# Row maxima of masked attention scores: the mask penalty added by TensorE in PSUM instead of by VectorE in the reduction

## The chip, the core and the metric

The kernel runs on one core of one Trainium2 chip. The metric is the device time of one execution in microseconds. The time before is the median of three runs; one further execution was profiled, and all durations, starts and waits below come from that one.

## The reference, cut to what matters

A gated block with cross attention and a quantised feed-forward product, for 16 batches of 112 query rows, 375 keys, width 256 and 16 heads of 16 columns:

```python
qh = _split_heads(q @ Wq.T + bq)          # q = layernorm(x)
kh = _split_heads(k @ Wq.T + bq)          # k = v = ctx
vh = _split_heads(v @ Wq.T + bq)
scores = jnp.einsum('bhqd,bhkd->bhqk', qh, kh) / jnp.sqrt(jnp.float32(DK))
scores = jnp.where(mask == 0, jnp.float32(-1000000000.0), scores)
p_attn = jax.nn.softmax(scores, axis=-1)
x = jnp.einsum('bhqk,bhkd->bhqd', p_attn, vh)
...
x = x + jnp.tanh(g_xattn[0]) * attention(layernorm(x), ctx)
x = x + jnp.tanh(g_ffn[0]) * int8_product(layernorm(x), rhs)
```

The mask (16 x 1 x 112 x 375, int32) is all ones in the inputs that are timed. The kernel must still treat any mask rightly.

## The kernel before, in words

All five engines run one hand-written order. A period `t` has 12 units `u`. In period t the attention of batch t runs, while the stages ahead of it run for batches t+1 to t+3 and those behind it for t-1 and t-2. Periods go from -3 to 17; `PERIODS`, `JOBS` and `ROW_HEADS` fix which engine does what in which unit, and each engine's program is written in that order, with semaphores between them.

The scores are computed twice. The **row scores** (`row_scores`, queries on the partitions, 112 x 375 in PSUM) only serve the maximum of each row; VectorE takes it (`max_of_row`, L701 to L712). The operands are float32 numbers split into bf16 parts, and lie stacked in `q_stack` and `k_stack` (96 rows). Three PSUM banks (NR = 3) hold row scores; TensorE waits on `s_max` for a bank. Sixteen heads per batch are spread over the units by `ROW_HEADS` = (1, 2, 1, 2, 1, 1, 1, 2, 1, 2, 1, 1), one period ahead of their use. After eight heads GpSimd splits the maxima into three bf16 parts (`split_max`, L952 to L965); TensorE transposes them (`max_transpose`, L387, jobs "m0" in unit 8 and "m1" in unit 2 of the next period), ScalarE copies them out (L611), and a DMA in SP's queue (`max_rows`, L292) puts them as three more rows into `q_stack`. The **transposed scores** (`scores_t`, keys on the partitions) then come out with the maximum already subtracted; ScalarE takes the exponential (L556), and `pv` multiplies by v.

The mask becomes `penalty` (0 or -2^100, bf16, `make_penalties`, L746, four batches at a time). `sum_penalties` on TensorE and `lowest_penalty` on VectorE (L752) find out by period 1 whether anything is masked at all; TensorE reads the flag ahead of period 2 (`FIRST_BRANCHED`). There are two programs for TensorE: with `masked` true, `scores_t` adds the penalty by a matmul against the identity; periods -3 to 1 always run it, and the later periods run it only where something is masked. With the inputs here the unmasked one runs from period 2 on. VectorE has a single program; it adds the penalty in every reduction. Jobs on TensorE share two PSUM banks in turn (`job_ps`), so a job also waits until the job two before it has been read; in period 1 "k0" so follows "ot".

GpSimd has one queue: per period `split_max` of heads 8 to 15, `k_rest`, `q_rest`, rstd of x, `k_low`, `q_low`, `split_max` of heads 0 to 7, `add_bo`, `k_rest`, `add_up`, and at the end of a period rstd of x1 (L985, L988), `k_low` (L935) and `quant_scale` (L994 to L1004), which waits for `centre` on VectorE (L796, L797). SP has one queue as well: in period 0, behind `max_rows(1, 0)`, it issues two mask loads (`MASK_LOADS`) and the FFN weights (L326 to L328). VectorE quantises the weight (`ffn_weight`, L833 to L849, unit 9 of period 0), and TensorE transposes it (L485, unit 0 of period 1).

Of the kernel before, what the change touches and what calls it, by code (L numbers as in the profile page):

```python
# [28 lines left out]
BF16 = mybir.dt.bfloat16  # L29
I32 = mybir.dt.int32  # L30
ALU = mybir.AluOpType
ACT = mybir.ActivationFunctionType
AX_X = mybir.AxisListType.X
# [3 lines left out]
INT8_MAX = 127.0  # L37
LN_EPS = 1e-5
AMAX_FLOOR = 1e-12
LOWEST = -3.0e38  # L40

HI, MID, LO = 0, 1, 2
Q_PARTS = (HI, HI, HI, MID, MID, LO)
# [3 lines left out]
def flamingo_gated_block(nc, x, ctx_t, mask, g_xattn, g_ffn, wq_t, bq, wo_t, bo, rhs_t, out):  # L47
    NB, S, D = x.shape
    KEYS = mask.shape[2]
# [4 lines left out]
    HH = H // 2  # L54
# [6 lines left out]
    TERMS = DK * len(Q_PARTS)  # L61
    STACK = TERMS + 3
    VW = DK + 1
    NR, NT, NJ, NP_, NB4 = 3, 2, 2, 6, 4
    MB, NC = 4, 4
    assert NB % MB == 0 and NB % 2 == 0

    with ExitStack() as stack_:  # L68
        def sb(name, shape, dt=F32):
            return stack_.enter_context(nc.sbuf_tensor(name, shape, dt))  # L70

        def bank(name):
            return stack_.enter_context(nc.psum_tensor(name, [P, 512], F32))

        def sem(name):
            return stack_.enter_context(nc.semaphore(name))
# [3 lines left out]
        ident_bf = sb("ident_bf", [P, P], BF16)  # L80
# [25 lines left out]
        penalty = sb("penalty", [S, NB, KPAD], BF16)  # L106
# [15 lines left out]
        q_stack = sb("q_stack", [P, NB4, HH, DC, S], BF16)  # L122
        k_stack = sb("k_stack", [P, NB4, HH, DC, KPAD], BF16)
        v_ones = sb("v_ones", [P, 4, KC, H, VW])
        masked_scores = sb("masked_scores", [S, NR, KEYS], BF16)
        row_max = sb("row_max", [S, 2, H])
        minus_max = sb("minus_max", [S, HH])
        m_rest = sb("m_rest", [S, HH])
# [24 lines left out]
        rows_ps = [bank(f"rows_ps{i}") for i in range(NR)]  # L153
# [30 lines left out]
        s_pen = sem("penalty_ready")  # L184
        s_khi, s_krest, s_kmid, s_klo = (sem(f"k_{n}_ready") for n in ("hi", "rest", "mid", "lo"))
        s_qhi, s_qrest, s_qmid, s_qlo = (sem(f"q_{n}_ready") for n in ("hi", "rest", "mid", "lo"))
        s_rows = sem("row_scores_ready")
        s_max = sem("row_max_ready")
        s_mpart = sem("max_parts_ready")
# [26 lines left out]
        def jobs_at(t, u):  # L216
            table = FIRST_JOBS if t == START else JOBS
            return [(k, t + lag) for k, lag in table.get(u, []) if 0 <= t + lag < NB] + ONCE_JOBS.get((t, u), [])
# [17 lines left out]
        def has(b):  # L236
            return 0 <= b < NB

        def heads_in(u):
            return range(sum(ROW_HEADS[:u]), sum(ROW_HEADS[:u + 1]))  # L240

        def stacked(eng, landed, b, blocks):

            eng.wait_ge(landed[b % NB4], 16 * blocks * (b // NB4 + 1))
# [99 lines left out]
        def _(pe):  # L344
            def bank_free(kind, b):

                i = job_at[(kind, b)]
                if i >= NJ:
                    k, bb = order[i - NJ]
                    pe.wait_ge(s_read[k], bb + 1)  # L350

            def mm(out_, lhs_t, rhs, start=True, stop=True):
                return nc.tensor.matmul(out_, lhs_t, rhs, start=start, stop=stop, skip_group_check=True)  # L353
# [77 lines left out]
                "q8": q_int_transpose, "ff": ffn_product,  # L431
            }

            def row_scores(b, h):
                if h == 0:
                    stacked(pe, s_kst, b, len(K_PARTS))
                    stacked(pe, s_qst, b, len(Q_PARTS))
                r = H * b + h
                if r >= NR:
                    pe.wait_ge(s_max, r - NR + 1)  # L440
                mm(rows_ps[r % NR][0:S, 0:KEYS], q_stack[0:TERMS, b % NB4, h % HH, h // HH, :],
                   k_stack[0:TERMS, b % NB4, h % HH, h // HH, 0:KEYS]).then_inc(s_rows, 1)

            def scores_t(n, masked):

# [62 lines left out]
            def period(t, masked):  # L508
                for u in range(UNITS):
                    n = UNITS * t + u  # L510
                    if has(t + 1):
                        for h in heads_in(u):
                            row_scores(t + 1, h)
                    if 0 <= n + 1 < UNITS * NB:
                        scores_t(n + 1, masked)
                    for kind, b in jobs_at(t, u):
                        bank_free(kind, b)
                        run[kind](b).then_inc(s_job[kind], 1)
                    if 0 <= n - 1 < UNITS * NB and (n - 1) % KC == KC - 1:
                        for m in range(n - KC, n):  # L520
                            pv(m)
# [4 lines left out]
            for t in PERIODS:  # L526
                if t < FIRST_BRANCHED:
                    period(t, True)
            pe.wait_ge(s_flag, 1)
            unmasked = pe.value_load(unmasked_flag[0:1, 0:1], min_val=0, max_val=1)  # L530
            with pe.If(unmasked):
                for t in PERIODS:
                    if t >= FIRST_BRANCHED:
                        period(t, False)
# [157 lines left out]
        def _(dve):  # L692
# [8 lines left out]
            def max_of_row(b, h):  # L701

                r = H * b + h
                dve.wait_ge(s_rows, r + 1)
                if h == 0:
                    dve.wait_ge(s_pen, b // MB + 1)
                    if b >= 2:
                        dve.wait_ge(s_mpart, 2 * (b - 1))
                nc.vector.tensor_tensor_reduce(  # L709
                    out=masked_scores[:, r % NR, :], in0=rows_ps[r % NR][0:S, 0:KEYS],  # L710
                    in1=penalty[:, b, 0:KEYS], scale=1.0, scalar=LOWEST, op0=ALU.add, op1=ALU.max,
                    accum_out=row_max[:, b % 2, h:h + 1]).then_inc(s_max, 1)  # L712

            def k_mid(b, a):
                dve.wait_ge(s_krest, DC * b + a + 1)
# [152 lines left out]
            for t in PERIODS:  # L868
                for u in range(UNITS):
# [5 lines left out]
                    for h in heads:  # L875
                        max_of_row(t + 1, h)
# [217 lines left out]
```

## Time and profile before

| | |
|---|---|
| median of three runs | 331.13 us (330.75 to 331.7) |
| the profiled execution, its own time | 330.86 us |
| its span, first to last instruction | 329.0 us |
| mean granted TensorE clock | 0.942 of full speed |
| TensorE matmuls busy | 274.0 us, 83% |
| VectorE busy | 232.4 us, 71% |
| ScalarE busy | 182.6 us, 55% |
| GpSimd busy | 176.0 us, 53% |
| 256 fused add and max on VectorE (L709) | 132.4 us busy |
| 256 row-score matmuls on TensorE | 77.3 us busy |

The busy times of single groups are sums of durations, and durations of neighbouring instructions can overlap. A matmul's duration includes its way through the array: two of them in a row start closer to each other than one lasts. An idle time in square brackets names what ended it.

### The profile page before, as it was taken

Reading aid. Unit: us, or ns where it says so; the run is one execution under the profiler, and the core shown is the slowest. Engines: PE = TensorE matmul, PEld = TensorE weight load, DVE = VectorE, ACT = ScalarE, POOL = GpSimd, SP = SyncE. Lnnn points to the kernel's source line nnn. Section 1 sums busy time; section 2 is a strip of 40 time slices with the busy share of each in tenths; the row PEclk is TensorE's granted clock in tenths of the full one; section 3 lists DMA queues with packets and bytes.
Section 4 is the critical chain, followed back from the end, with each engine's and each line's share of the span. In section 5 each row is a group of like instructions: output and inputs, shape, how many; then the busy total and the mean of one; then the engine's idle time right before and its main releaser. Section 6 shows DMA issues by size and latency. Waiting matters only on the chain. (4 is left out here: it accounts for less than half of the span.)

```text
span 329.0 us, 9656 instructions
## 1 busy us (share of the span) xinstructions
PE 274.0 (83%) x3249; PEld 194.4 (59%) x3249; DVE 232.4 (71%) x792; ACT 182.6 (55%) x452; POOL 176.0 (53%) x428
## 2 busy tenths in 40 slices
PE   1687796499898989898989898989999898796951
PEld 1354464366666666676667676767666676574620
DVE  2148571787979787878787887878787887874242
ACT  1452565054667666667676666666757576554410
POOL 3475550363757484756666575757575747423132
PEclk9977999599999999999999999999999999988765
DMA  7897959422363636353635445545353515100100
GB/s 205 91 230 171 234 147 257 95 76 69 96 168 97 170 96 170 93 160 106 172 94 143 121 111 149 141 117 129 121 131 114 135 41 144 49 5 1 30 15 16
DMA packets 37969, 38.74 MB, mean 118 GB/s; under 512 B 17712, under 2 KB 35488, under 8 KB 37920
## 3 DMA queue, kind: packets, MB, share of 16 engines
q1 hardware_dynamic: 37920, 38.12, 45.0%
q8 instruction: 27, 0.44, 0.5%
q14 instruction: 22, 0.18, 0.2%
HBM read 11.57 MB, written 1.84 MB: 41 GB/s over the span
## 5 line engine op out<-in xcount | busy, mean ns | idle before, releaser
L709 DVE CUSTOM_DVE_ANT_0 masked_scores<-rows_ps,penalty 112x375 bf16<-112x375 f32 x256 | 132.4, 543 | 42.1 <-PE rows_ps L353 41.3
L556 ACT ACTIVATE p_t<-st_ps 128x448 f32<-128x448 f32 (+1 forms) x192 | 103.3, 542 | 42.3 <-PE st_ps L353 41.8
L353 PE MATMUL rows_ps<-k_stack,q_stack 96*112 96x375 bf16 x256 | 77.3, 345 | 2.2 <-DVE row_max L709 1.6
L353 PEld LDWEIGHTS st_ps<-q_stack,k_stack 99*128 99x128 bf16 x768 | 56.9, 100 | 26.8 <-ACT p_t L556 6.9
L353 PE MATMUL st_ps<-q_stack,k_stack 99*128 99x112 bf16 x768 | 70.7, 215 | 2.0 <-ACT p_t L556 0.7
L353 PE MATMUL job_ps<-ctx_sb,wq_sb 128*128 128x375 f32 x128 | 51.1, 525 | 8.3 <-DMA ctx_sb<-ctx_t_in 6.7
L353 PE MATMUL o_ps<-p_t,v_ones 128*17 128x112 f32 (+1 forms) x1536 | 52.4, 269 | 0.1
L353 PEld LDWEIGHTS o_ps<-p_t,v_ones 128*17 128x17 f32 (+1 forms) x1536 | 34.7, 100 | 12.4 <-issue 7.1
L353 PEld LDWEIGHTS rows_ps<-k_stack,q_stack 96*112 96x112 bf16 x256 | 29.5, 131 | 20.8 <-issue 9.4
L935 POOL TENSOR_TENSOR k_part<-k_rest,k_part 128x375 bf16<-128x375 f32 x32 | 28.6, 894 | 20.7 <-issue 14.1
L927 POOL TENSOR_TENSOR k_rest<-k,k_part 128x375 f32<-128x375 f32 x32 | 28.1, 879 | 19.3 <-ACT k_part L571 18.2
L564 ACT ACTIVATE k<-job_ps,bq_sb 128x375 f32<-128x375 f32 x32 | 18.4, 574 | 33.9 <-PE job_ps L353 33.9
L353 PEld LDWEIGHTS job_ps<-ctx_sb,wq_sb 128*128 128x128 f32 x128 | 23.6, 204 | 18.2 <-issue 9.0
L387 PE MATMUL job_ps<-ident_bf,m_part 112*24 112x112 bf16 x32 | 6.9, 216 | 21.2 <-POOL m_part L963 20.2
L985 POOL TENSOR_SCALAR var<-mv 112x1 f32<-112x1 f32 x16 | 3.4, 212 | 39.0 <-DVE mv L790 39.0
L366 PE MATMUL job_ps<-ident,k 128*128 128x128 f32 (+1 forms) x96 | 20.9, 300 | 0.5 <-ACT q L598 0.5
L709 DVE DVE_READ_ACCUMULATOR2_ANT row_max<- 112x1 f32 x256 | 20.9, 82 | 0.0
L580 ACT COPY v_ones<-job_ps 128x256 f32<-128x256 f32 (+1 forms) x48 | 17.5, 366 | 4.5 <-PE job_ps L366 4.4
L353 PE MATMUL job_ps<-y_t,wq_sb 128*128 128x112 f32 x128 | 17.6, 280 | 1.3 <-ACT y_t L589 1.3
L1010 POOL TENSOR_TENSOR final<-ffn,x 112x256 f32<-112x256 f32 x15 | 10.9, 728 | 12.8 <-issue 9.1
L611 ACT COPY m_t<-job_ps 24x112 bf16<-24x112 bf16 x32 | 7.5, 236 | 18.3 <-PE job_ps L387 18.3
L387 PEld LDWEIGHTS job_ps<-ident_bf,m_part 112*24 112x24 bf16 x32 | 2.8, 89 | 25.1 <-issue 22.4
(92 smaller groups left out, 415.8 us busy)
## 6 DMA issues: line engine op xcount, KB each, us to landing
k_stack<-k_part SPq DMA_DIRECT2D x96, 192.0 KB, 2.9
ctx_sb<-ctx_t_in SPq DMA_DIRECT2D x16, 375.0 KB, 3.9
q_stack<-q_part SPq DMA_DIRECT2D x96, 56.0 KB, 2.4
mask_sb<-mask_in SPq DMA_DIRECT2D x4, 656.2 KB, 6.8
x_sb<-x_in SPq DMA_DIRECT2D x8, 224.0 KB, 3.9
out_dram<-final SPq DMA_DIRECT2D x7, 224.0 KB, 2.4
q_stack<-m_t SPq DMA_DIRECT2D x32, 5.2 KB
wq_sb<-wq_t_in SPq DMA_DIRECT2D x1, 256.0 KB, 4.0
```

The costliest lines, as they stand in the source:

```text
L353: return nc.tensor.matmul(out_, lhs_t, rhs, start=start, stop=stop, skip_group_check=True)
L366: ins = nc.tensor.transpose(job_bank(f"v{c}", b)[0:CHUNK[c], a * P:(a + 1) * P], k32[:, b % 2, a, c * P:c * P + CHUNK[c]], ident[:, :])
L387: return nc.tensor.transpose(job_bank(f"m{a}", b)[0:3 * HH, 0:S // 2].bitcast(BF16), m_part[:, a, :, :].rearrange("q n h -> q (n h)"), ide ...
L556: nc.scalar.activation(p_t[0:CHUNK[c], n % NP_, :], st_ps[n % NT][0:CHUNK[c], 0:G * S], ACT.Exp).then_inc(s_p, 1)
L564: nc.scalar.activation(k32[:, b % 2, a, :], job_bank(f"k{a}", b)[:, 0:KEYS], ACT.Identity, bias=bq_sb[:, a:a + 1]).then_inc(s_read[f"k{a}" ...
L580: nc.scalar.copy(v_ones[0:n, b % 4, c, :, 0:DK].rearrange("k (a h) d -> k a h d", a=DC), job_bank(f"v{c}", b)[0:n, 0:D].rearrange("k (a d ...
L611: nc.scalar.copy(m_t[:, a, :], job_bank(f"m{a}", b)[0:3 * HH, 0:S // 2].bitcast(BF16)).then_inc(s_read[f"m{a}"], 1)
L709: nc.vector.tensor_tensor_reduce(out=masked_scores[:, r % NR, :], in0=rows_ps[r % NR][0:S, 0:KEYS], in1=penalty[:, b, 0:KEYS], scale=1.0, ...
L927: nc.gpsimd.tensor_tensor(k_rest[:, a, :], k32[:, b % 2, a, :], k_part[:, b % 2, HI, a, 0:KEYS], ALU.subtract).then_inc(s_krest, 1)
L935: nc.gpsimd.tensor_tensor(k_part[:, b % 2, LO, a, 0:KEYS], k_rest[:, a, :], k_part[:, b % 2, MID, a, 0:KEYS], ALU.subtract).then_inc(s_klo, 1)
L985: settle(nc.gpsimd.tensor_scalar(var2[:, :], mv2[:, 1:2], LN_EPS, 1.0, ALU.add, ALU.mult))
L1010: nc.gpsimd.tensor_tensor(final[:, b // 2 % 2, b % 2, :], ffn[:, :], x1[:, b % 2, :], ALU.add).then_inc(s_final, 1)
```

## The change

VectorE no longer adds the penalty. `max_of_row` becomes a plain `tensor_reduce` with maximum, from PSUM into `row_max`; the tile `masked_scores` and the constant `LOWEST` go. In `row_scores` TensorE, in the masked program alone, first multiplies the identity by the penalty of this batch into the same bank and then adds the scores to it. The wait for the penalty moves from VectorE to TensorE, at head 0 of a batch.

```diff
-            def row_scores(b, h):
+            def row_scores(b, h, masked):
                 if h == 0:
                     stacked(pe, s_kst, b, len(K_PARTS))
                     stacked(pe, s_qst, b, len(Q_PARTS))
                 r = H * b + h
                 if r >= NR:
                     pe.wait_ge(s_max, r - NR + 1)
+                if masked:
+                    if h == 0:
+                        pe.wait_ge(s_pen, b // MB + 1)
+                    mm(rows_ps[r % NR][0:S, 0:KEYS], ident_bf[0:S, 0:S], penalty[:, b, 0:KEYS], True, False)
                 mm(rows_ps[r % NR][0:S, 0:KEYS], q_stack[0:TERMS, b % NB4, h % HH, h // HH, :],
-                   k_stack[0:TERMS, b % NB4, h % HH, h // HH, 0:KEYS]).then_inc(s_rows, 1)
+                   k_stack[0:TERMS, b % NB4, h % HH, h // HH, 0:KEYS], not masked).then_inc(s_rows, 1)
...
-                            row_scores(t + 1, h)
+                            row_scores(t + 1, h, masked)
...
                 dve.wait_ge(s_rows, r + 1)
-                if h == 0:
-                    dve.wait_ge(s_pen, b // MB + 1)
-                    if b >= 2:
-                        dve.wait_ge(s_mpart, 2 * (b - 1))
-                nc.vector.tensor_tensor_reduce(
-                    out=masked_scores[:, r % NR, :], in0=rows_ps[r % NR][0:S, 0:KEYS],
-                    in1=penalty[:, b, 0:KEYS], scale=1.0, scalar=LOWEST, op0=ALU.add, op1=ALU.max,
-                    accum_out=row_max[:, b % 2, h:h + 1]).then_inc(s_max, 1)
+                if h == 0 and b >= 2:
+                    dve.wait_ge(s_mpart, 2 * (b - 1))
+                nc.vector.tensor_reduce(row_max[:, b % 2, h:h + 1], rows_ps[r % NR][0:S, 0:KEYS], AX_X, ALU.max
+                                        ).then_inc(s_max, 1)
```

## Rows read from the trace of the kernel before

**Rows 1.** Stretches: length, busy PE, PEld, DVE, ACT, POOL, PEclk, DMA share, GB/s.
```profile
62.00:83.00 21.00, 20.62 (x219) 14.32 (x220) 17.84 (x60) 9.61 (x23) 10.95 (x22) 0.91 0.21 57
...
100.00:280.00 180.00, 164.75 (x2144) 120.84 (x2141) 147.33 (x511) 118.10 (x301) 114.55 (x280) 1.00 0.46 126
```

**Rows 2.** Waits of the whole span: us in total, times, longest.
```profile
PE job_ps L387 <- POOL m_part L963: 20.2, 15, 2.7
```

**Rows 3.** TensorE in order of time, one steady period: start, length, instructions.
```profile
149.21 0.32 PE L353 MATMUL rows_ps<-k_stack,q_stack 96*112 96x375 bf16 x1
...
154.27 0.21 PE L387 MATMUL job_ps<-ident_bf,m_part 112*24 112x112 bf16 x1 [1.29 <-POOL m_part L963]
...
171.24 0.21 PE L387 MATMUL job_ps<-ident_bf,m_part 112*24 112x112 bf16 x1 [1.29 <-POOL m_part L963]
```

**Rows 4.** VectorE and GpSimd in the same period; below, all instances: min/median/max.
```profile
147.99 0.55 DVE L709 CUSTOM_DVE_ANT_0 masked_scores<-rows_ps,penalty 112x375 bf16<-112x375 f32 x1 [0.16 <-PE rows_ps L353]
...
149.57 0.55 DVE L709 CUSTOM_DVE_ANT_0 masked_scores<-rows_ps,penalty 112x375 bf16<-112x375 f32 x1 [0.66 <-PE rows_ps L353]
149.80 0.90 POOL L935 TENSOR_TENSOR k_part<-k_rest,k_part 128x375 bf16<-128x375 f32 x1
...
150.04 0.80 DVE L796 TENSOR_SCALAR centred<-x,mv 112x256 f32<-112x256 f32 x1
...
151.47 0.31 POOL L994 TENSOR_SCALAR amax_n<-amax,rstd 112x1 f32<-112x1 f32 x1 [0.78 <-DVE amax L797]
...
L796 DVE TENSOR_SCALAR centred<-x,mv x16: 347/799/845, 82.3 to 320.4; 112x256 f32<-112x256 f32 x16
```

**Rows 5.** Groups, shapes apart: count | busy us, mean ns | idle before.
```profile
L709 DVE CUSTOM_DVE_ANT_0 masked_scores<-rows_ps,penalty 112x375 bf16<-112x375 f32 x256 | 132.4, 543 | 42.1 <-PE rows_ps L353 41.3
...
L709 DVE DVE_READ_ACCUMULATOR2_ANT row_max<- 112x1 f32 x256 | 20.9, 82 | 0.0
...
L752 DVE TENSOR_REDUCE masked_min<-job_ps 1x1 f32<-1x375 f32 x4 | 2.1, 524 | 0.0
```

**Rows 6.** VectorE in order of time: each reduction, with the instruction behind it.
```profile
40.08 0.50 DVE L752 TENSOR_REDUCE masked_min<-job_ps 1x1 f32<-1x375 f32 x1
40.51 0.53 DVE L709 CUSTOM_DVE_ANT_0 masked_scores<-rows_ps,penalty 112x375 bf16<-112x375 f32 x1
...
153.56 0.52 DVE L709 CUSTOM_DVE_ANT_0 masked_scores<-rows_ps,penalty 112x375 bf16<-112x375 f32 x1
154.00 0.08 DVE L709 DVE_READ_ACCUMULATOR2_ANT row_max<- 112x1 f32 x1
```

**Rows 7.** TensorE, SP and VectorE in order of time, periods 0 and 1.
```profile
35.48 0.35 PE L353 MATMUL st_ps<-ident_bf,penalty 112*128 112x448 bf16 x1 [1.15 <-DMA q_stack<-m_t]
...
40.63 0.22 PE L387 MATMUL job_ps<-ident_bf,m_part 112*24 112x112 bf16 x1 [0.76 <-DVE masked_min L752]
...
48.58 0.77 SPq L292 DMA_DIRECT2D q_stack<-m_t  x1
...
59.17 0.69 DVE L833 TENSOR_REDUCE rhs_amax<-rhs_sb 128x2 f32<-128x512 f32 x1 [8.46 <-DMA wo_sb<-wo_t_in]
...
61.98 0.59 PE L485 MATMUL job_ps<-ident_bf,rhs_qt 128*128 128x128 bf16 x4 [7.27 <-DVE rhs_qt L844]
...
69.77 0.36 PE L353 MATMUL st_ps<-q_stack,k_stack 99*128 99x112 bf16 x4
...
69.77 0.42 DVE L770 TENSOR_TENSOR attn<-job_ps,inv_sum 112x256 f32<-112x256 f32 x1
...
76.81 0.22 PE L387 MATMUL job_ps<-ident_bf,m_part 112*24 112x112 bf16 x1 [0.26 <-DVE masked_min L752]
```

**Rows 8.** TensorE: a row-score matmul and its follower, period 0; then the penalty group.
```profile
45.03 0.33 PE L353 MATMUL rows_ps<-k_stack,q_stack 96*112 96x375 bf16 x1
45.20 0.35 PE L353 MATMUL st_ps<-ident_bf,penalty 112*128 112x448 bf16 x1
...
L353 PE MATMUL st_ps<-ident_bf,penalty 112*128 112x448 bf16 x25 | 9.1, 362 | 1.1 <-DMA q_stack<-m_t 1.1
```

More of the change, by code:

```diff
@@ L39 @@
 AMAX_FLOOR = 1e-12
-LOWEST = -3.0e38
 HI, MID, LO = 0, 1, 2
@@ L124, in flamingo_gated_block @@
         v_ones = sb("v_ones", [P, 4, KC, H, VW])
-        masked_scores = sb("masked_scores", [S, NR, KEYS], BF16)
         row_max = sb("row_max", [S, 2, H])
```

## The prediction

> **What bounds the kernel now.** I read four views, in this order. First the busy times by stage: in period 1 and in the steady stretch TensorE is busy 98 and 92% of the time, VectorE 85 and 82% [rows 1]. So TensorE's queue sets the pace, and VectorE matters only where TensorE waits for something that VectorE delays. Second the waits: the largest of TensorE is 20.2 us in 15 waits of the transpose of the split maxima (L387) for GpSimd [rows 2]; once per period, 14 of the 15 in periods 2 to 15. Third, TensorE in order of time over one period: the transpose "m1" starts at 154.27 and again at 171.24, a period of 16.97 us, of which 1.29 us is this wait and the rest follows without a gap [rows 3]. Fourth, VectorE and GpSimd over the same stretch, to see what makes m1 late [rows 4]. The chain starts at TensorE: the row scores of head 15 start at 149.21 [rows 3], their maximum at 149.57, `centred` (L796) at 150.04, and `amax_n` on GpSimd at 151.47 after the absolute maximum (L797); the rest of `quant_scale` and `split_max` then stand in GpSimd's queue ahead of m1. Beside it runs a second branch: the maximum of head 14 at 147.99, `k_mid` and the statistics behind it, GpSimd's rstd, `k_low` (L935) at 149.80 for 0.90, so to 150.70. `centred` lasts 0.80 in this place and ends at 150.84, just behind `k_low`, while its shortest instance lasts 347 ns [rows 4]: I read that as `centred` waiting until `k_low` is off the SBUF path that both use. Either branch holds one row maximum (head 14 or head 15), not sixteen. In a steady period, then, only one maximum of the sixteen lies on the path.
>
> The beginning is another regime. Periods -1, 0 and 1 run the masked program, and between periods 0 and 1 TensorE stands 7.27 us for the quantised FFN weight, while VectorE stands 8.46 us for its load [rows 7].
>
> **VectorE: one reduction in place of the fused pair.** Removed are 256 fused instructions of 543 ns and their 256 accumulator read-outs of 82 ns; the nearest row for the new one is L752, the same operation on 375 fp32 columns of PSUM, 524 ns, though on one partition [rows 5]. Taken as busy time this is 256 x (543 + 82 - 524) = 26 us. But busy time overstates it: durations overlap. In the same position (behind a bn_aggr) the fused one starts at 153.56 and what follows at 154.00, 0.44 later; L752 starts at 40.08 and what follows at 40.51, 0.43 later [rows 6]. The read-out starts with the next instruction and lies beside it. So a maximum occupies VectorE nearly as long as before; the result is out 0.02 to 0.10 us sooner (543 against 524 ns, and at most the read-out's 82). I take 0.03 on the path per period: x 14 periods = 0.4 us gained. Ends: 0.10 x 14 = 1.4 gained; and, since L752 has one partition and the new one 112, a loss of 0.02 x 14 = 0.3 isn't excluded.
>
> The Trainium skill, "VectorE: DVE Perf Modes", section "The DRAIN you can't avoid", says that the next operation starts only when the pipeline of the one before is empty, and its rules advise fewer operations. By that the read-out would cost its full 82 ns and the 1.4 us above would be the gain. This trace disagrees: the next start comes 0.44 us after a start whose own duration is 0.52. The same page's "Rules for kernel authors" calls `tensor_reduce` the slowest VectorE operation and advises against it on a hot path; by that nothing at all would be gained here, and the sum would be 0.4 higher. The row of 524 against 543 ns lies between the two.
>
> **TensorE: 48 more matmuls, not 256.** `masked` is true for t < 2, and row scores run one period ahead, so batches 0, 1 and 2 get the penalty matmul: 3 x 16 = 48. The unmasked program (208 heads) is unchanged on TensorE. The trace holds 25 penalty matmuls of the transposed scores, as the first 25 of the 192 units would have, so the unmasked branch is what runs afterwards [rows 8]. Price: in the same program a row-score matmul of 375 columns at 45.03 is followed at 45.20 by the next matmul, 0.165 us; the weight loads lie beside the stream [rows 8]. The new one has the same 375 columns and bf16 type: 0.165 us, below nothing excluded, as TensorE can't issue it for free; twice that where the granted clock is at its lower level (just behind the 7.27 us stall), but that only moves other work into the faster time, so I keep 0.165. 48 x 0.165 = 7.9 us, if nothing hid any of it. By stage:
>
> - *Period -1 (batch 0, 16 heads, 2.6 us).* The maxima follow each other at VectorE's pace, 0.44 to 0.47 us apart [rows 4, 6]; TensorE with two matmuls needs 0.33. The first transposed scores start at 35.48 after waiting 1.15 us for the landing of the max rows, which had SP's queue in between [rows 7]. After m0, four heads are left ahead of it, 0.66 us, inside 1.15; what m0 itself comes later eats most of the rest. I take +0.2 (0 to 0.8; uncovered it would be 2.6).
> - *Period 0 up to m0 (12 heads, 2.0 us).* m1 at 40.63 waits 0.76 us for `lowest_penalty` on VectorE [rows 7]. TensorE brings four new matmuls ahead of it (0.66, inside 0.76), and the wait's own end moves with the two of heads 0 and 1: +0.3. Then eight heads without slack: 1.3. So m0 of batch 1, whose copy releases SP's instruction at 48.58 [rows 7], comes 0.2 + 0.3 + 1.3 = 1.8 us later. Behind that instruction SP's queue holds the two mask loads and both weight loads (MASK_LOADS, L326 to L328), so the FFN weight lands later by the same amount, less 0.2 for the context load and later stack fills that overlap it less: VectorE's L833, now at 59.17, comes +1.6 (0.8 to 2.0).
> - *Five heads (12 to 15 of batch 1, head 0 of batch 2).* 0.8 us under the 7.27 us stall: nothing. Without that cover they would cost 0.8.
> - *Period 1 behind the stall (15 heads, 2.5 us).* Two places give back. k0 needs the bank of "ot", free only after L770 at 70.19, while TensorE is through the scores before it at about 69.97, so 0.2 is hidden; and VectorE's own delay there by later heads adds nothing. m0 at 76.81 waits 0.26 for the last `lowest_penalty` [rows 7]. 2.5 - 0.2 - 0.3 = 2.0. Period 2 begins with the chain by head 14, one matmul ahead of head 15: 0.1 less, so +1.9 (1.4 to 2.5).
>
> The wait for the penalty (s_pen) moves from VectorE's queue to TensorE's; only batch 0 could meet it, and the penalty of batches 0 to 3 is made before the first row scores. For the others the count is long reached. The new matmul waits for the bank (s_max) before it can start, so the loop bank free - penalty - scores - maximum is 0.165 longer; with three banks that is 1.4 us of VectorE work against some 0.7. Nothing.
>
> **Sum.** +1.6 + 1.9 - 0.4 = +3.1 us. The profiled execution has a span of 329.0 and a time of 330.86, so 1.86 lie around it; 330.86 + 3.1 = 333.96. It lies 0.27 below the median of the runs, 331.13, so for the median I write 334.1.
>
> **The rivals.**
>
> *Slower, but little: the weight load doesn't move, and the read-out counts in full.* If the transfers between 49 and 59 us are bound by bandwidth from earlier work rather than by their issue, the +1.6 falls away; with 1.4 gained instead of 0.4: 1.9 - 1.4 = +0.5, 331.6. For it: VectorE waits 8.5 us for a load. Against it: SP issues the mask loads only after m0's copy, in order. 0.12.
>
> *Faster: the two branches on VectorE and GpSimd swap.* If the maximum of head 15 is done before `k_low` starts at 149.80, `centred` runs in 0.35 and `amax_n` follows `k_low` at once, some 0.7 us sooner. Over 14 periods that is 9.8 us, 334.1 - 9.8 = 324.3. It decides from 0.24 us onwards (150.04 to 149.80); a reduction that starts at 149.57 with 375 columns doesn't fit into 0.23, and `k_low` itself would come sooner. 0.05.
>
> *Slower by more: the reduction on 112 partitions costs more than L752.* With 0.1 us more per maximum, both on the path and in the busy start (59 to 70 us, eight maxima): 1.8 + 0.8 = 2.6 more, 336.7. Nothing speaks for it but the one partition of L752; the reductions on 112 partitions (L797, 256 columns) look alike in kind. 0.06.
>
> *The change doesn't reach only the first three batches.* If the masked program ran throughout, 208 x 0.165 = 34 us more, 368. The 25 penalty matmuls speak against it. 0.01.
>
> *The forecast* has the rest, 0.76. Its low end takes every lower term, 331.13 + 0.8 + 1.4 - 1.4 = 331.9; its high end every upper one, 331.13 + 2.0 + 2.5 + 0.3 and 0.2 for the spread of runs, 336.1.
>
> **How the numbers follow.** Time 334.1. Its own ends are 331.9 and 336.1, and the first rival (331.6) and the third (336.7) lie just outside; with 336.2 above, no more than 2 in 10 is left out. About 0.3% (1.0 us) is what a measurement of this kernel can tell from no change: same is 330.1 to 332.1. That takes most of the first rival (0.12, a part of it above) and a little of the forecast's lower end: 0.12. Faster is the second rival and a remainder: 0.06. Slower: 0.82.
>
> **What would show it.** In the profile of the changed kernel: 48 matmuls rows_ps <- ident_bf, penalty; the maximum over the FFN weight (L833 before) near 60.8; the branch into period 2 about 3.5 us later; the period still near 16.94 us with a wait of about 1.26 at m1; no read-out on VectorE and its busy time down by some 26 us without the end moving. I am wrong if the period changes by over 0.1 us, if L833 starts where it did, or if `centred` falls to 0.35.

## The result, and the profile after

| | before | after |
|---|---|---|
| median of 15 runs each, same chips | 330.0 us | 332.65 us |
| ratio, 95% interval | | 1.0078, 1.0055 to 1.0101 |
| profiled execution, span | 329.0 us | 330.8 us |
| first row scores (TensorE) | 23.44 | 24.07 |
| SP's max rows of batch 1, ahead of the mask and weight loads | 48.58 | 50.61 |
| VectorE's maximum over the FFN weight | 59.17 | 60.13 |
| TensorE leaves the stall | 61.98 | 62.94 |
| m1 of period 2 | 86.37 | 89.98 |
| m1 to m1 in the steady periods | 16.97 | 16.91 |

The change makes the kernel slower by 0.8%, 2.65 us between the medians. The forecast was 334.1 against a median of 331.13, a ratio of 1.009. The ratios of the experiments leave out executions over 1.5% above the fastest of the same kernel.

From the profile of the changed kernel: busy times, then the two groups that are new or changed (count | busy, mean ns | idle before).

```profile
PE 279.1 (84%) x3297; PEld 199.6 (60%) x3297; DVE 229.6 (69%) x536; ACT 182.7 (55%) x452; POOL 181.5 (55%) x428
...
L709 DVE TENSOR_REDUCE row_max<-rows_ps 112x1 f32<-112x375 f32 x256 | 131.2, 540 | 47.6 <-PE rows_ps L351 45.0
...
L351 PE MATMUL rows_ps<-penalty,ident_bf 112*112 112x375 bf16 x48 | 16.7, 348 | 1.9 <-DVE row_max L709 1.0
```

There are 48 new matmuls, as read from the code. The plain maximum lasts 540 ns on 112 partitions, against 543 for the fused operation and 524 for the one on one partition [rows 5]. The 256 read-outs are gone, but VectorE's busy share fell from 71 to 69% and its busy time by 2.8 us only. The forecast had said 26 us; the sums of durations of these groups fell by 22.1 us (132.4 and 20.9 before, 131.2 now), and the rest of the difference is that the read-outs had lain beside other instructions.

TensorE, SP and VectorE of the changed kernel in order of time, periods 0 to 2; they answer to [rows 7].

```profile
35.92 0.35 PE L351 MATMUL st_ps<-ident_bf,penalty 112*128 112x448 bf16 x1 [0.68 <-DMA q_stack<-m_t]
...
41.37 0.22 PE L385 MATMUL job_ps<-ident_bf,m_part 112*24 112x112 bf16 x1 [0.41 <-DVE masked_min L750]
...
50.61 0.77 SPq L290 DMA_DIRECT2D q_stack<-m_t  x1
51.43 0.97 SPq L264 DMA_DIRECT2D mask_sb<-mask_in  x2
...
60.13 0.69 DVE L831 TENSOR_REDUCE rhs_amax<-rhs_sb 128x2 f32<-128x512 f32 x1 [7.24 <-DMA wo_sb<-wo_t_in]
...
62.94 0.58 PE L487 MATMUL job_ps<-ident_bf,rhs_qt 128*128 128x128 bf16 x4 [5.37 <-DVE rhs_qt L842]
...
89.98 0.21 PE L385 MATMUL job_ps<-ident_bf,m_part 112*24 112x112 bf16 x1 [0.68 <-POOL m_part L961]
```

The two waits that were to cover matmuls shrink as forecast: 1.15 to 0.68 us, 0.76 to 0.41. The max rows leave 2.03 us later, but the weight is there only 0.96 later. The first row scores had already started 0.63 late, behind a DMA; over all kernels here they start between 22.6 and 24.1 us, with and without the new matmuls. The stall is 5.37 in place of 7.27 us.

The same kernel in a steady period; it answers to [rows 3, 4].

```profile
140.75 0.21 PE L385 MATMUL job_ps<-ident_bf,m_part 112*24 112x112 bf16 x1 [1.23 <-POOL m_part L961]
...
151.41 0.55 DVE L709 TENSOR_REDUCE row_max<-rows_ps 112x1 f32<-112x375 f32 x1
...
153.19 0.90 POOL L933 TENSOR_TENSOR k_part<-k_rest,k_part 128x375 bf16<-128x375 f32 x1
153.49 0.75 DVE L794 TENSOR_SCALAR centred<-x,mv 112x256 f32<-112x256 f32 x1
...
154.87 0.30 POOL L992 TENSOR_SCALAR amax_n<-amax,rstd 112x1 f32<-112x1 f32 x1 [0.78 <-DVE amax L795]
...
157.65 0.21 PE L385 MATMUL job_ps<-ident_bf,m_part 112*24 112x112 bf16 x1 [1.22 <-POOL m_part L961]
```

The wait at m1 is 1.23 for 1.29, the period 16.90 here. `centred` still ends with `k_low`: 154.24 against 154.09.

TensorE's granted clock in two places of both kernels, by stretches (length, busy times of the five engines' rows, then the clock as a share of 2.4 GHz, DMA share, GB/s). First the kernel before:

```profile
62.00:66.00 4.00, 4.00 (x39) 2.78 (x40) 4.00 (x14) 0.68 (x2) 2.60 (x7) 0.52 0.00 0
66.00:70.00 4.00, 4.00 (x54) 2.77 (x52) 3.93 (x16) 2.12 (x6) 3.26 (x5) 1.00 0.03 7
...
302.00:309.40 7.40, 6.93 (x84) 5.11 (x84) 1.16 (x3) 3.74 (x10) 0.01 (x1) 0.58 0.01 3
```

and the changed one:

```profile
62.00:66.00 4.00, 3.06 (x32) 2.05 (x33) 3.96 (x9) 0.53 (x1) 1.90 (x3) 0.57 0.08 14
66.00:70.00 4.00, 4.00 (x22) 2.89 (x21) 2.59 (x8) 1.76 (x5) 2.81 (x7) 0.58 0.00 0
...
305.00:311.30 6.30, 5.73 (x83) 4.24 (x82) 1.17 (x3) 3.58 (x10) 0.00 (x0) 0.74 0.01 3
```

and, with the same start and nearly the same stall (5.57 us), the kernel with the matmuls alone (below):

```profile
66.00:70.00 4.00, 4.00 (x51) 2.99 (x53) 3.78 (x14) 2.29 (x6) 2.88 (x6) 1.00 0.01 1
```

After the stall the clock is at its lower level (1.2 GHz) in all three. In the kernel before it rises at about 65.9 us, 3.9 behind the end of the stall, in the changed kernel at about 69.4, 6.4 behind. At the end the last transposed scores after m1 take 7.4 us at a mean clock of 0.58 before and 6.4 at 0.74 after. So the profiled execution lost time in period 1 and got back 1.0 us at the end, neither of which the forecast held. The other kernels speak against the change as the cause of either. Five of them have the same 48 matmuls and a stall of 5.5 to 5.6 us, and there the lower clock lasts 3.3 to 4.5 us behind it. The last transposed scores take 7.4 us with the matmuls alone, and 6.2 to 7.1 in kernels of both kinds further below.

### The profile page after: what moved, and what is told of

Same layout as the page of the kernel before. It is cut to its first block and busy times, and to the rows that moved or that the text cites. A ratio compares the mean times of both kernels' runs of the same rounds, so it can differ in the third digit from the quotient of the medians.

```text
span 330.8 us, 9496 instructions
## 1 busy us (share of the span) xinstructions
PE 279.1 (84%) x3297; PEld 199.6 (60%) x3297; DVE 229.6 (69%) x536; ACT 182.7 (55%) x452; POOL 181.5 (55%) x428
## 5 line engine op out<-in xcount | busy, mean ns | idle before, releaser
L709 DVE TENSOR_REDUCE row_max<-rows_ps 112x1 f32<-112x375 f32 x256 | 131.2, 540 | 47.6 <-PE rows_ps L351 45.0
L351 PE MATMUL rows_ps<-k_stack,q_stack 96*112 96x375 bf16 x256 | 78.3, 339 | 0.0
L351 PE MATMUL rows_ps<-penalty,ident_bf 112*112 112x375 bf16 x48 | 16.7, 348 | 1.9 <-DVE row_max L709 1.0
L351 PE MATMUL job_ps<-wo_sb,attn_t 128*112 128x256 f32 x64 | 17.6, 399 | 0.1
L716 DVE CAST k_part<-k_rest 128x375 bf16<-128x375 f32 x32 | 11.1, 347 | 9.3 <-POOL k_rest L925 9.3
```

The costliest lines, as they stand in the source:

```text
L709: nc.vector.tensor_reduce(row_max[:, b % 2, h:h + 1], rows_ps[r % NR][0:S, 0:KEYS], AX_X, ALU.max).then_inc(s_max, 1)
L716: nc.vector.tensor_copy(k_part[:, b % 2, MID, a, 0:KEYS], k_rest[:, a, :]).then_inc(s_kmid, 1)
```

## The experiments

All ratios are to the kernel before, on the same chip. Executions of one kernel here spread over some 5 us, so a ratio of about ten runs has an interval of 0.3 to 0.5% to either side; single stretches of the profiles settle more than the medians do. Each kernel has one profiled execution.

### The reduction alone

```diff
-                            row_scores(t + 1, h, masked)
+                            row_scores(t + 1, h, False)
```

> The changed kernel without any penalty matmul ahead of the row scores: VectorE's plain maximum alone, the mask left out of the maxima (the transposed scores still get it). Theory: the reduction shortens each steady period by 0.06 us (from 16.97 to 16.91, as between the two profiles), so about 0.8 us less than the kernel before in the time, ratio 0.9975, and the first transposed scores, the FFN weight and the first branch stand where they stood before. Rival: the 0.06 us comes from how the periods lie after the later start and not from the reduction: then the period is 16.97 again and the ratio 1.000.

Ratio 0.999, 0.9956 to 1.0024: from the times alone unclear. The trace of this kernel (SP and VectorE, then TensorE):

```profile
50.62 1.77 SPq L264 DMA_DIRECT2D mask_sb<-mask_in  x2
...
63.65 0.69 DVE L831 TENSOR_REDUCE rhs_amax<-rhs_sb 128x2 f32<-128x512 f32 x1 [11.73 <-DMA wo_sb<-wo_t_in]
...
158.97 0.21 PE L385 MATMUL job_ps<-ident_bf,m_part 112*24 112x112 bf16 x1 [1.22 <-POOL m_part L961]
175.88 0.21 PE L385 MATMUL job_ps<-ident_bf,m_part 112*24 112x112 bf16 x1 [1.23 <-POOL m_part L961]
```

The period is 16.91 without any penalty matmul: the 0.06 us is the reduction's. The two other kernels here with the plain maximum and few matmuls have the same 16.91 to 16.92. The other half of the expectation missed. The weight came at 63.65 and not at 59.2; from the mask loads to the maximum over the weight it took 13.03 us, against 9.78 in the profile of before. This execution took 334.88 us, 3 above the kernel's median of 331.81, so the late weight tells of this execution and not of the kernel's usual one.

### The matmuls alone

The fused operation stays (with its tile and its waits), the 48 matmuls are added; the penalty is added twice. The lines added in `row_scores`, the rest of the edit left out:

```diff
+                if masked:
+                    if h == 0:
+                        pe.wait_ge(s_pen, b // MB + 1)
+                    mm(rows_ps[r % NR][0:S, 0:KEYS], ident_bf[0:S, 0:S], penalty[:, b, 0:KEYS], True, False)
```

> The kernel before plus the 48 penalty matmuls, with the fused add and max on VectorE kept (it adds the penalty a second time). Theory: m1 of period 2 moves from 86.4 to about 90.0 us and nothing is given back in the periods, so 3.6 us more than before, ratio 1.011. Rival: VectorE's shorter operation hides part of the matmuls in the start, so that here the start costs more, 5 us or above, ratio 1.015.

Ratio 1.0023, 0.9978 to 1.0068. The interval excludes the 1.011 expected, but five of the twelve executions are left out of it; over all of them the medians are 333.43 and 331.56, a ratio of 1.0056. The times alone thus don't show that the matmuls cost anything. The trace of this kernel:

```profile
59.51 0.69 DVE L837 TENSOR_REDUCE rhs_amax<-rhs_sb 128x2 f32<-128x512 f32 x1 [7.41 <-DMA wo_sb<-wo_t_in]
...
156.01 0.21 PE L387 MATMUL job_ps<-ident_bf,m_part 112*24 112x112 bf16 x1 [1.27 <-POOL m_part L967]
172.97 0.21 PE L387 MATMUL job_ps<-ident_bf,m_part 112*24 112x112 bf16 x1 [1.28 <-POOL m_part L967]
```

The period is 16.96, so nothing is given back there, as expected; m1 of period 2 stands at 88.19, 1.8 us behind before and not 3.6. From the end of the stall to there it takes 25.86 us, 1.5 more than before (24.39); in the changed kernel's profile it was 27.04, with the low clock for longer. The start was cheaper than the changed kernel's profile had made it look. The span is 329.1 us, no longer than before, since the stretch between the last two m1 takes 13.5 us here and 14.9 before. That stretch takes 13.4 to 16.2 us over the profiles, with and without the new matmuls, so a span by itself prices the change no better than to 2 or 3 us.

### The matmuls of batch 2 alone

```diff
-                            row_scores(t + 1, h, masked)
+                            row_scores(t + 1, h, masked and t + 1 == 2)
```

Batches 0 and 1 leave the mask out of their maxima.

> The changed kernel with the penalty matmul for batch 2 alone (16 of the 48; batches 0 and 1 leave the mask out of their maxima). Theory, two separate stretches: the FFN weight arrives as in the kernel before, VectorE's maximum over it at 59.2 us and not at 60.1, and of the 3.6 us at m1 of period 2 about 1.0 goes; time 1.7 to 2.0 us above before, ratio 1.006. Rival: all of the loss is in period 1 (TensorE at its lower clock for longer after the stall), and the time doesn't fall against the changed kernel, ratio 1.008; or the low clock lasts as long as before (to about 65.5 us, not 69.3), since it hung on the work and not on chance.

Ratio 1.0084, 1.0044 to 1.0124: that holds the 1.006 expected as well as the rival's 1.008. The trace:

```profile
49.11 1.77 SPq L264 DMA_DIRECT2D mask_sb<-mask_in  x2
...
62.74 0.69 DVE L831 TENSOR_REDUCE rhs_amax<-rhs_sb 128x2 f32<-128x512 f32 x1 [12.33 <-DMA wo_sb<-wo_t_in]
```

The weight didn't come at 59.2; its load took 13.63 us from the issue of the mask loads. So the first step of the theory failed, and the matmuls of batches 0 and 1, taken away, gave nothing back in this execution, since the load behind them lasted longer. It was the slowest of ten: seven took 334.5 to 336.1 us, three 331.1 to 332.7. The rival put all of the loss into period 1 and its lower clock. That lasted 5.5 us behind the stall here, longer than before, and from the end of the stall to m1 of period 2 it took 26.70 us, 2.3 more than before.

### The matmuls up to m0 alone

```diff
-                            row_scores(t + 1, h, masked)
+                            row_scores(t + 1, h, masked and (t + 1, h) < (1, 12))
```

28 of the 48; the other heads leave the mask out of their maxima.

> The changed kernel with the penalty matmul only for batch 0 and for heads 0 to 11 of batch 1, so up to the m0 that releases the mask and weight loads (the other heads leave the mask out of their maxima). Nine profiles so far: from the issue of the two mask loads to VectorE's maximum over the FFN weight it takes 8.7 to 8.9 us where batches 0 and 1 have the penalty matmul, 9.8, 13.0 and 13.6 where they have not; the k_stack fills follow the mask loads 4.94 us later in the first kind, 4.46 in the second. Theory one: the fills compete with the loads, and 0.48 us decides; here the fills follow after 4.46 again, so the load takes 9.8 us or more. Theory two: what was queued ahead of the mask loads (the context and x loads) has drained by more when m0 is later; that holds here, so 8.7 to 8.9. Time: with 8.8 us the weight is ready as in the changed kernel and the 15 heads of period 1 cost nothing, 1.0 us above the kernel before less 0.8, ratio 1.000; with 13 us about 1.012.

Ratio 0.9999, 0.9964 to 1.0033, as expected for a short load. The trace:

```profile
51.08 0.95 SPq L264 DMA_DIRECT2D mask_sb<-mask_in  x2
...
60.24 0.69 DVE L831 TENSOR_REDUCE rhs_amax<-rhs_sb 128x2 f32<-128x512 f32 x1 [7.87 <-DMA wo_sb<-wo_t_in]
```

From the mask loads to the maximum over the weight it takes 9.16 us, with the stack fills 4.45 us behind the mask loads. That is between the two kinds, nearer to the short one, and speaks for the later m0 (theory two) against the fills (theory one). Ten profiles have this load behind the masks: 8.70 to 8.93 us in six with all matmuls of batches 0 and 1, 9.16 here, and 9.78, 13.03 and 13.63 in the three with none. The issue of the two masks itself took 0.95 to 0.97 us in the quick ones and in before, 1.77 in the two long ones. That fewer bytes stand ahead in the queues is a likely reason; it was not isolated, and the two long loads come from executions at the slow end of their kernels, so chance may have a part.

The 28 matmuls with the shorter reduction thus cost nothing that shows: m1 of period 2 comes 1.1 us later than before, and the reduction gives most of that back. The whole change costs 0.8%, so the larger part of the loss hangs on the other 20, five of them under the stall, 15 in period 1. From the end of the stall to m1 of period 2 it takes 24.43 us here, where those 15 are missing, against 24.39 before and 25.7 to 27.0 in the seven profiles that have both the stall and all 15. The ratio's interval leaves room for about 1 us of cost for the 28.

### The matmul in every head

```diff
-                            row_scores(t + 1, h, masked)
+                            row_scores(t + 1, h, True)
```

> The changed kernel with the penalty matmul in all 256 heads. Theory: TensorE sets the period except for the 1.23 us wait at m1; of 16 x 0.165 = 2.64 us per period about four heads (0 to 3, 0.66 us) come inside that wait and cost nothing, so the period grows by 2.0 to 18.9 us and the wait shrinks to 0.6; 13 periods give 26 us, 358 to 359 us. Rival one: nothing hides, 34 us more, 367. Rival two: VectorE and GpSimd set the period and TensorE has room, then under 10 us more.

The time is 348.64 us, ratio 1.0517, 1.0451 to 1.0583, and so 10 us under the expectation. One period of this kernel:

```profile
124.98 0.21 PE L385 MATMUL job_ps<-ident_bf,m_part 112*24 112x112 bf16 x1 [0.41 <-POOL m_part L961]
...
143.40 0.21 PE L385 MATMUL job_ps<-ident_bf,m_part 112*24 112x112 bf16 x1 [0.41 <-POOL m_part L961]
```

The period is 18.42, 1.51 longer; the wait is 0.41, 0.82 shorter. 0.82 is five matmuls, those of head 15 and of heads 0 to 3: they come between head 14, from whose scores the chain of m1 starts, and m1. Of the other eleven (1.81 us) another 0.3 goes into small waits: in unit 9 of the changed kernel, two row scores and the next transposed ones take 0.62 us from start to start, with two more matmuls between them 0.69. TensorE sets the period outside that wait, but 16 matmuls cost 1.5 us and not 2.6: expected was 2.0.

### Head 14 or head 15 twice

```diff
+                if h == 14 and b >= 3:
+                    nc.vector.tensor_reduce(extra[:, b:b + 1], rows_ps[r % NR][0:S, 0:KEYS], AX_X, ALU.max)
                 nc.vector.tensor_reduce(row_max[:, b % 2, h:h + 1], rows_ps[r % NR][0:S, 0:KEYS], AX_X, ALU.max
```

> The changed kernel with the maximum of head 14 taken twice for batches 3 to 15 (the first result goes to a tile that nobody reads): 0.46 us more on VectorE ahead of the statistics, GpSimd's rstd and k_low. Theory: the branch by head 14 and k_low is the one that ends last; k_low (L933) starts 0.46 later and the period grows by that, 16.91 to 17.37, 13 periods 6 us, 338 to 339. Rival: the branch by head 15 ends last, then the period stays at 16.91 or grows by under 0.2.

> The same for head 15. Theory: centred (L794) starts 0.46 later, but its end hangs on the end of k_low on GpSimd, 0.60 us after its own start, so it only gets shorter (0.75 to about 0.35) and the period grows by under 0.2 us. Rival: centred lasts 0.75 for a reason of its own, then everything behind it moves by 0.46 and the period becomes 17.37.

Head 14: ratio 1.0443 (1.036 to 1.0525), period 17.54, 0.63 longer where 0.46 was expected. Head 15: ratio 1.0031 (0.9987 to 1.0075), period 16.96, 0.05 longer, as expected. First the trace with head 14 twice:

```profile
155.85 1.21 DVE L797 TENSOR_SCALAR centred<-x,mv 112x256 f32<-112x256 f32 x1
156.01 0.90 POOL L936 TENSOR_TENSOR k_part<-k_rest,k_part 128x375 bf16<-128x375 f32 x1
...
157.69 0.31 POOL L995 TENSOR_SCALAR amax_n<-amax,rstd 112x1 f32<-112x1 f32 x1 [0.77 <-DVE amax L798]
```

and with head 15 twice:

```profile
151.38 0.90 POOL L936 TENSOR_TENSOR k_part<-k_rest,k_part 128x375 bf16<-128x375 f32 x1
...
152.12 0.34 DVE L797 TENSOR_SCALAR centred<-x,mv 112x256 f32<-112x256 f32 x1
```

Of the two branches the one by head 14 ends last, and one reduction there is worth its 0.46 us and more per period; one at head 15 is worth nearly nothing, as `centred` only gets shorter. In both, `centred` ends 0.15 to 0.18 us behind `k_low`, whether it lasts 1.21, 0.75 or 0.34. The Trainium skill, "SBUF — State Buffer", section "Who interferes with whom", says that an instruction of VectorE in a 2-port mode and GpSimd exclude each other for the whole instruction, and that who issues first goes first. The exclusion agrees: `centred` lasts 0.34 us where `k_low` is nearly over at its start, and up to 1.21 where it isn't. On the order these rows say less: with head 14 twice `centred` starts 0.16 us ahead of `k_low` and still ends behind it, but GpSimd was then still in the rstd operation, which had started at 155.49, ahead of `centred`.

The median of head 14 twice, 345.94 us, is 13.3 above the changed kernel's, on two runs, and 13 x 0.63 = 8 us of it are the longer periods. In its profile three of the periods last 19.10 to 19.20 us in place of 17.54, 4.9 us together, and in each the granted clock drops to its lower level for over 3 us. One of the three:

```profile
175.00:178.00 3.00, 1.34 (x17) 1.00 (x13) 2.93 (x9) 1.84 (x5) 2.28 (x9) 1.00 0.86 231
...
180.00:182.00 2.00, 2.00 (x30) 1.45 (x23) 1.25 (x5) 0.06 (x1) 1.72 (x3) 0.50 0.21 43
```

TensorE was busy 1.34 of 3 us just before, with a wait of 1.86 at m1. The other periods have the same wait and no drop, and in the steady periods of all other kernels here, where the wait is 1.30 us at most, no such long period occurs. That the longer wait brings the drop is thus likely, but not shown.

### The cover taken away: the weights loaded earlier

```diff
-                if t == 0:
+                if t == -1:
                     for dst, src in ((rhs_sb, rhs_t), (wo_sb, wo_t)):
                         sp.dma_start(dst[:], src).then_inc(s_weights, 16)
```

> The kernel before with the loads of the two weight matrices (rhs and wo) issued one period earlier, ahead of the two late mask loads. Theory: the load of the FFN weight gates TensorE by 5.4 to 10.9 us at the start of period 1 (four profiles so far), and with the loads early that wait goes; VectorE then quantises in its own order and TensorE waits under 1 us. m1 of period 2 comes about 6 us earlier, time 323 to 325 us, ratio 0.975 to 0.985, and the runs lie closer together, since the load's length was what varied. Rival: the mask loads behind it are what is late, then the penalty of batches 8 to 15 holds VectorE and with it TensorE, and under 2 us are gained.

> The changed kernel with the same move of the weight loads. Theory: the stall that hid five heads and the earlier lateness is gone, so the penalty matmuls now cost nearly all of theirs: 0.3 in period -1, 2.2 in period 0 and 2.4 in period 1, 4.9 us up to m1 of period 2 against the kernel before with the same move; less 0.8 from the periods, 4.1 us more than that one, 327 to 329 us. Rival: the lateness of the start is absorbed by something else that gates (the mask loads), then the two kernels with the early weights lie within 2.5 us of each other.

The kernel before with this move: 321.24 us, ratio 0.9707 (0.966 to 0.9755), a larger gain than expected. The changed one with it: 323.71, 0.977 (0.9725 to 0.9816), where 327 to 329 us was expected. Six runs each lie within 2.8 and 1.5 us. The stall is gone: TensorE transposes the quantised weight without a wait, at 54.26 and 57.18. m1 of period 2 stands at 77.58 and 81.37. First the kernel before with the move:

```profile
54.26 0.39 PE L485 MATMUL job_ps<-ident_bf,rhs_qt 128*128 128x128 bf16 x4
...
77.58 0.21 PE L387 MATMUL job_ps<-ident_bf,m_part 112*24 112x112 bf16 x1 [0.90 <-POOL m_part L963]
```

then the changed one with it:

```profile
57.18 0.39 PE L487 MATMUL job_ps<-ident_bf,rhs_qt 128*128 128x128 bf16 x4
...
81.37 0.21 PE L385 MATMUL job_ps<-ident_bf,m_part 112*24 112x112 bf16 x1 [0.69 <-POOL m_part L961]
```

There are 3.8 us between them, where 4.9 was expected, and 3.1 us between the spans (318.7 and 321.8). The medians are 2.5 us apart, which is the rival's bound, so the times don't settle between the two expectations. Without a stall, and with the clock at its full level from 46 to 82 us in both, the profiles of this pair price the change most cleanly. The 48 matmuls cost 3.8 us of their 7.9: 2.1 up to m0 of batch 1, 0.8 for the five heads that had lain under the stall, 0.9 in period 1. Over the next eleven periods the reduction gives 0.45 back, 0.04 per period.

### The chain of m1 shortened, and both moves

```diff
                     if u == 0 and has(t):
                         split_max(t, 1)
+                    if u == 0 and has(t + 2):
+                        k_low(t + 2, 0)
...
-                    if u == 11 and has(t + 3):
-                        k_low(t + 3, 0)
```

> The changed kernel with k_low of heads 0 to 7 moved on GpSimd from ahead of quant_scale to behind split_max of the next unit. Theory: k_low (0.90 us) keeps centred waiting and stands in GpSimd's queue; without it centred lasts 0.35, amax_n comes about 0.8 us sooner and the wait at m1 falls from 1.23 to about 0.4, the period from 16.91 to 16.1, 13 periods 10 us, ratio to before 0.975 to 0.98. Rival: k_low is then late for the k_stack fill or for k_rest and q_rest behind it, TensorE waits there instead, and the period stays within 0.2 of 16.91.

> The kernel before with both moves, the weight loads early and k_low later, the fused add and max kept. Theory: the gains add, 9.5 us from the loads (321.2 in an earlier run of that alone) and 10 us from the periods: 311, ratio 0.94. Rival: one of them covers the other's time, ratio 0.96 or above.

> The changed kernel with both moves. Theory: the wait at m1 no longer hangs on the maximum of head 14, so the plain maximum's 0.05 us per period counts less, and the 48 matmuls cost 3.8 us as with the early loads alone: 3 to 4 us above the kernel before with both moves, 315. Rival: with VectorE's queue tighter at the faster period the shorter reduction is worth 0.1 us and more per period, and the two versions come out within 1.5 us of each other.

The changed kernel with `k_low` later: ratio 0.9919 (0.989 to 0.9948). One period of it, and all instances of `centred` (min/median/max ns):

```profile
137.54 0.21 PE L385 MATMUL job_ps<-ident_bf,m_part 112*24 112x112 bf16 x1 [0.82 <-POOL m_part L961]
...
149.81 0.55 DVE L709 TENSOR_REDUCE row_max<-rows_ps 112x1 f32<-112x375 f32 x1 [0.71 <-PE rows_ps L351]
150.27 0.34 DVE L794 TENSOR_SCALAR centred<-x,mv 112x256 f32<-112x256 f32 x1
...
154.03 0.21 PE L385 MATMUL job_ps<-ident_bf,m_part 112*24 112x112 bf16 x1 [0.81 <-POOL m_part L961]
...
L794 DVE TENSOR_SCALAR centred<-x,mv x16: 343/344/353, 84.3 to 315.6; 112x256 f32<-112x256 f32 x16
```

`centred` falls from 752 to 344 ns and the wait to 0.82, the period to 16.49: 0.42 gained per period, half of what was expected. Once `k_low` is out of the way the branch by head 15 ends last: its maximum waits 0.71 us for TensorE's scores, and `centred` follows at once. It can't start sooner than those scores.

With both moves: the kernel before 316.27 us, ratio 0.956 (0.9518 to 0.9601); the changed one 319.43, 0.9668 (0.9615 to 0.972). Expected were 311 and 315; both miss by the gain of `k_low` that was put too high. The distance between them, 3.2 us, is as expected. So the version that beats both keeps the fused operation and has both moves. Its period is 16.50, that of the changed kernel with them 16.50 too: behind the branch by head 15 even the 0.06 us of the plain maximum are gone.

## Why the prediction was right, and where its steps missed

**Direction and size.** Slower, 1.009 forecast, 1.0078 measured; 3.1 us forecast, 2.65 between the medians. (331.13 + 3.1 is 334.2, not the 334.1 written.) The two terms of the start were off, in the profile in opposite ways, and the last stage wasn't in the sum. That the total came within half a us is in part luck. The five other kernels with the same start and stall have m1 of period 2 between 1.7 and 2.5 us later than before, not 3.6; less what the reduction gives back that is 1.0 to 1.8 us, and the rest of the 2.65 is not accounted for. Nor do the parts add up by their times: 0.999 for the reduction alone and 1.0023 (1.0056 over all executions) for the matmuls alone, against 1.0078; the intervals are wide enough for that.

**One maximum of sixteen on the path.** Right, and shown: the period changes by 0.06 us where the durations of VectorE's groups fall by 22.1 us in sum, and doubling head 14 shifts it while doubling head 15 doesn't. The prediction left open which of the two branches ends last; it is head 14's. The gain was put at 0.03 us, measured 0.06, within its bounds of -0.02 to 0.10. From m1 of period 2 to the last m1 the changed kernel regains 0.6 us (3.61 late, then 3.00); forecast was 0.4 over 14 periods.

**The read-out lies beside the next instruction.** Right. Its full 82 ns would have given 0.10 per period. But the prediction's own sign, busy time down by some 26 us, doesn't fit this: instructions that lie beside others add little to a busy time, and it fell by 2.8. Where the prediction sets the trace against the Trainium skill, "VectorE: DVE Perf Modes", section "The DRAIN you can't avoid", it gives only half of what stands there: the Trainium skill adds in that section that a next instruction that isn't held starts earlier. The start after 0.44 us, with no wait between the two, doesn't contradict that.

**48 matmuls at 0.165 us.** Right in number and price. In the changed kernel's profile the first three, each with its row scores behind it, make six matmuls that start 0.16 to 0.17 us apart.

**Period -1 and period 0, +1.6 at the weight.** Mis-sized: 0.96 in the changed kernel's profile, and 0.1 to 0.6 in the five others with the same start. The eight heads without slack are right: from m1 of period 0 to m0 of batch 1 it takes 7.42 us before (40.63 to 48.05) and 8.72 after (41.37 to 50.09), 1.3 more. The lateness at SP was nearly as forecast (2.03 against 1.8, with 0.6 of a later start in it). The step that failed is "less 0.2 for the context load and later stack fills": the load became shorter by 1.1 us against the profile of before. So the first rival, that the weight doesn't come later, was nearer to the truth at this one place than its chance of 0.12. Its other half, that the read-out counts in full, did not come. The mask loads themselves do start 2.04 us later, as SP issues in order; the load ends about when it did.

**Period 1, +1.9.** In the profile 2.65, in the six others with all matmuls of batch 2 and with the stall 1.3 to 2.3, without a stall 0.9. From m1 of period 1 to m1 of period 2 it takes 21.0 to 21.1 us in the eight other kernels with these matmuls and 19.6 to 20.4 in the five without, so about 1.0 of the cost lies there, with or without a stall; what is left lies in the units ahead of it, which run at the lower clock when they follow a stall. "That only moves other work into the faster time" failed in the profiled execution: it took the low clock to end at the same moment, and there it lasted to about 69.4 us in place of 65.9. With 1.3 to 2.3 the term stands for a kernel with the stall.

**The cover of the five heads.** Right, and shown by the pair without a stall: there, from m0 of batch 1 to the transpose of the weight it takes 6.50 us (54.26 less 47.76) and with the matmuls 7.31 (57.18 less 49.87), 0.8 more, the price that the prediction named for the case without the cover. But the stall is no fixed time; it varies from 5.4 to 10.9 us over the profiles, and that hides or adds more than the whole change.

**The rivals.** The swap of `centred` and `k_low` didn't come: `centred` starts 0.30 us behind `k_low` in place of 0.24. It would have brought less than the 0.7 us per period that was put on it: with `k_low` moved away the gain is 0.42. A dearer reduction on 112 partitions: 540 ns, none.

**What was not in it.** The last stage took 1.0 us less in the changed kernel's profile, by the granted clock. From the last m1 to the end of the span it takes 25.3 to 27.4 us over all profiles, with and without the new matmuls, so this is no effect of the change that a single profile could show. Whether the median holds any of it is open.

## What to carry to other kernels

Ask of an expensive-looking group how many of its members lie on the chain that sets the period, and by which start-to-start distance; here one of sixteen per period did, and 22 us of summed durations were worth 0.6 to 0.8 us. A matmul added to the engine that sets the pace costs the time from its start to the next one's (0.165 us here), except where it comes ahead of a wait that it doesn't lengthen; count those covers one by one. Where TensorE stands for a load, its length varies from execution to execution and perhaps with the edit: move the load first (3% here), then measure the edit. And before a stretch of one profile is put down to an edit, look at the same stretch in other kernels that share the code there.

## What was unexpected of the hardware

- The same 1.8 MB of loads behind SP's max rows took from 8.7 to 13.6 us from issue to use. In seven kernels they were issued 15.5 us behind the first transposed scores and took 8.7 to 9.2; in three they were issued 13.9 us behind them and took 9.8, 13.0 and 13.6. With these loads one period earlier the runs of a kernel lie within 1.5 to 3.4 us (four to six runs each), otherwise within 2.8 to 8.6 (seven and more); so a part of the spread between executions may be theirs.
- `centred` on VectorE ended behind GpSimd's `k_low` even where it had started 0.16 us ahead of it, with GpSimd still at work on the operation before.
- After the stall the granted clock stayed at its lower level for 3.3 to 6.4 us of full TensorE work, and not by the length of the stall: 6.4 us after one of 5.4, 3.3 after one of 5.5, 3.9 after one of 7.3.
